# GpSimd makes the low parts of the logarithm behind its sixth product of a tile instead of behind its fifth

### Which function is being tuned?

```python
x_dbl = jnp.einsum('bld,ed->ble', u, x_proj_w)          # u = silu(conv(x @ W_u))
dt_in, Bmat = x_dbl[..., :1], x_dbl[..., 1:]
delta = jax.nn.softplus(dt_in * dt_w[:, 0] + dt_b)
A = -jnp.exp(A_param)
def step(h, inp):
    d_t, b_t = inp
    h = jnp.exp(A * d_t[..., None]) * h + d_t[..., None] * b_t[:, None, :]
    return (h, jnp.einsum('bdn,bn->bd', h, b_t))
y = (ys + u * D_param) * silu(z)
x = layernorm(x + y @ out_w.T + out_b)
# channel mixing: xr, xk mix each step with the one before
x = layernorm(x + sigmoid(xr @ W_r.T) * (relu(xk @ W_k.T) ** 2 @ W_v.T))
```

### What does the change do?

The split moves one place back in GpSimd's queue, behind product 5; nothing else changes.

```diff
             if live(c):
-                for p in range(5):
+                for p in range(6):
                     times_h(g, p)
             if 0 <= g + 2 < TILES:
                 split(g + 2)
             if live(c):
-                for p in range(5, 6):
+                for p in range(6, 6):
                     times_h(g, p)
```

### Where does the old version spend its time?

One profiled execution on the slowest core, in us unless ns is written; L12 is line 12 of the kernel. 1 busy time (PEld: TensorE's weight loads), 2 busy tenths in 40 slices (PEclk: granted clock), 3 DMA queues, 4 the chain that ended last, 5 costly groups with the idle time before them and its releaser, 6 DMA issues.

```text
span 3655.0 us, 52928 instructions; the slowest of 8 cores (3622.2 to 3655.0 us)
## 1 busy us (share of the span) xinstructions
PE 2785.1 (76%) x13728; PEld 1386.1 (38%) x13728; DVE 2815.5 (77%) x2864; ACT 2449.4 (67%) x3964; POOL 2699.0 (74%) x1224
## 2 busy tenths in 40 slices
PE   5446666879877798778877798678887698777876
PEld 2112222423543344433443345333444235432445
DVE  4656667878878788778788787878787787898855
ACT  4556666677767777577766776677775786676734
POOL 2566677878778877788777887787787787788840
PEclk9667777989989999989989898899998999988988
DMA  7877766656556555756565555655556565565550
GB/s 147 208 171 157 171 144 158 180 153 183 134 179 172 157 161 146 202 151 169 153 174 161 159 174 141 191 151 165 159 150 180 165 173 148 168 172 153 160 138 37
DMA packets 418997, 586.48 MB, mean 160 GB/s; under 512 B 42609, under 2 KB 331278, under 8 KB 409810
## 3 DMA queue, kind: packets, MB, share of 16 engines
q1 hardware_dynamic: 404370, 555.69, 54.5%
q0 software_dynamic: 14336, 27.40, 5.4%
HBM read 439.98 MB, written 180.88 MB: 170 GB/s over the span
## 4 chain that ended last, share of the span: by engine, by line
PE 35%; ACT 21%; DVE 13%; DMA 12%; issue 12%; POOL 4%; SPq 3%; ACTq 1%; DVEq 0%; POOLq 0%
PE p_d L649 23%; DVE s_hall L1365 11%; ACT s_dec L979 8%; PE p_Y L649 6%; PE p_e L649 5%; ACT L979 4%; DMA s_wkb<-wout_bf 4%; POOL s_hb L1563 3%; DMA s_xm<-wk 2%; DMA dl_rows<-s_sp 2%; DMA s_xm<-wr 2%; ACT s_u L1059 1%; POOL s_sp L1554 1%; ACT L1066 1%; DVE s_stat L1413 1%
## 5 line engine op out<-in xcount | busy, mean ns | idle before, releaser
L1563 POOL TENSOR_TENSOR s_hb<-s_hall,s_brep 128x1024 fp32r<-128x1024 f32 x1024 | 2397.0, 2362 | 626.4 <-DVE s_hall L1365 504.6
L1365 DVE TENSOR_TENSOR_SCAN s_hall<-s_dec,s_state,p_B 128x512 f32<-128x512 f32 x2032 | 2439.2, 1259 | 399.4 <-ACT s_dec L979 250.3
L979 ACT ACTIVATE s_dec<-p_e 128x1024 f32<-128x1024 f32 x1024 | 1046.8, 1022 | 736.3 <-PE p_e L649 676.4
L649 PE MATMUL p_Y<-s_hb,s_sel 128*128 128x512 f32 x2048 | 850.5, 507 | 158.4 <-POOL s_hb L1563 158.2
L649 PE MATMUL p_e<-s_x,s_wx 64*128 64x512 bf16 x2048 | 438.5, 421 | 482.1 <-ACT s_dec L979 447.5
L649 PEld LDWEIGHTS p_Y<-s_hb,s_sel 128*128 128x128 f32 x2048 | 390.6, 215 | 325.0 <-issue 269.4
L649 PEld LDWEIGHTS p_e<-s_x,s_wx 64*128 64x128 bf16 x2048 | 110.4, 94 | 875.6 <-issue 875.6
L1554 POOL TENSOR_TENSOR s_sp<-s_f,s_sp 128x1026 bf16<-128x1026 f32 x128 | 272.2, 2127 | 175.9 <-ACT s_sp L1017 175.8
L649 PE MATMUL p_d<-s_xbf,s_win 128*128 128x512 bf16 x896 | 296.2, 426 | 8.2 <-ACT s_u L1059 4.6
L649 PE MATMUL p_d<-s_xbf,s_wz 128*128 128x512 bf16 x1024 | 286.3, 389 | 10.1 <-ACT s_x1T L1125 10.0
L649 PE MATMUL p_d<-s_x1T,s_wkb 128*128 128x512 bf16 x896 | 250.5, 390 | 4.2 <-DMA s_wkb<-wk_bf 4.2
(11 more groups left out here) (133 smaller groups left out, 2790.0 us busy)
## 6 DMA issues: line engine op xcount, KB each, us to landing
s_x<-dl_rows SPq DMA_DIRECT2D x256, 512.0 KB, 7.3
dl_rows<-s_sp SPq DMA_DIRECT2D x128, 512.0 KB, 3.0
dl_rows<-s_sp SPq DMA_DIRECT2D x256, 256.0 KB, 3.5
s_wz<-win_bf SPq DMA_DIRECT2D x128, 256.0 KB, 8.8
s_wx<-wx_bf SPq DMA_DIRECT2D x128, 256.0 KB, 7.4
s_win<-win_bf SPq DMA_DIRECT2D x112, 256.0 KB, 4.4
s_wkb<-wk_bf SPq DMA_DIRECT2D x56, 512.0 KB, 7.5
s_wb<-wr_bf SPq DMA_DIRECT2D x28, 1024.0 KB, 8.2
```

Of the source, the lines that this page charges most:

```text
L649: return pe.matmul(out, lhsT, rhs, start=first, stop=last, skip_group_check=True)
L979: act.activation(flat(dec_of(P)), p_e[:], AF.Exp).then_inc(a_exp, 1)
L1365: dve.tensor_tensor_scan(out=h_of(g, p)[:, j, :], data0=dec_of(P)[:, j, :], data1=s_brep[g // KE % 2][:] if first else p_B[:], initial=s_s ...
L1563: pool.tensor_tensor(out=s_hb[P % 3][:], in0=h_of(g, p)[:], in1=s_brep[g // KE % 2][:].unsqueeze(1).to_broadcast([128, 2, TC]), op=OP.mult ...
```

### How long did it take before?

| what | before |
|---|---|
| time, median of 3 runs (lowest to highest) | 3769.52 us (3673.27 to 3794.04) |
| profiled execution: time / span of its slowest core | 3656.58 us / 3655.0 us |
| busy PE / DVE / ACT / POOL | 2785.1 (76%) / 2815.5 (77%) / 2449.4 (67%) / 2699.0 (74%) us |
| product L1563 on POOL, x1024 | 2397.0 us, mean 2362 ns; idle before it 626.4 us |
| split L1554 on POOL, x128 | 272.2 us, mean 2127 ns; idle before it 175.9 us |
| chain that ended last, by engine | PE 35%, ACT 21%, DVE 13%, DMA 12%, issue 12%, POOL 4%, SPq 3% |
| chain that ended last, by line | DMA s_wkb<-wout_bf 4%, POOL s_hb L1563 3%, DMA dl_rows<-s_sp 2%, POOL s_sp L1554 1% |
| load s_wb<-wr_bf / rows dl_rows<-s_sp, issue to landing | 8.2 us / 3.0 to 3.5 us (medians) |

### What was predicted before the run?

No engine is full; the loop of exponents, exponential and scan between TensorE's dense work paces each tile. 20 us less and 20 us more cancel, near the median of 3769.52 us: forecast 3765 us, range 3650 to 3795.

### Did it help?

New time over old: 1.031, so slower.

The change makes the kernel slower: the ratio to the kernel before is 1.031, 95% interval 1.025 to 1.038. The medians are 3780.27 us (4 runs, 3777.47 to 3819.36) against 3721.39 us (4 runs, 3655.12 to 3794.04). Ratios here come from runs in which the two halves of the chip were granted like clocks (two such runs each of the first two experiments), so they are not the quotients of such medians, and the lines of the first experiment are those of a core in the half that kept its clock.

What follows compares the result with a forecast made beforehand.

Steps and rivals of the forecast that it cites:

- The change swaps a split with a product.: In GpSimd's queue: no work is removed; a split of 2.15 us changes places with a product of 2.36 us.
- Cost on the loads of `wout`: SyncE's wout loads have no slack; TensorE waited for them 12 times, 12 x 2.36 = 28 us; 20 us counted.
- Cost only where the split had stood ready: There split and rows come 2.36 us later; tiles where it waited for ScalarE's cast, a third, pay nothing.
- The load of `s_wb` from `wr` has 2.5 us of slack and is just in time.: Behind the rows in SyncE's queue: lands near 1831.2, used at 1833.69, so still just in time when 2.36 us later.
- Gain of 20 us from products that end earlier.: One in eight of TensorE's waits for products (158.2 us in 175 times) would be product 5's: 20 us less.
- The strongest way to the other side: Slots 8 to 14: weight loads behind the rows lose their slack, 112 us, 3880 us, slower by 3%; slower had chance 0.05.

Runs made afterwards that it cites:

- the first two experiments: Change with GpSimd's transfers one product behind the split again: ratio 1.0189; kernel before with GpSimd's transfers right behind the split: 1.0142, both against the kernel before.
- the first experiment: The change, with product 6 made ahead of GpSimd's transfers, so one product again stands between split and transfers: ratio 1.0189 to the kernel before.
- its own control: Kernel before, with SyncE's loads of wout and some of wr, wk and wv issued ahead of the rows: ratio 0.9846 to the kernel before.

### Why was the prediction wrong?

The change made the kernel slower by 3.1% (ratio 1.031, 1.025 to 1.038); no change that can be told was forecast, at 3765 us. That the median, 3780.27 us, lies in the range of 3650 to 3795 us says nothing: the range was the spread of the runs before. The cause is DMA transfers, in two ways. The split's result, the rows of delta, is written to memory and read back by SyncE, whose one queue also issues the weight loads; GpSimd's own queue issues the load of the next chunk's x, and casts of weights in the first chunk, shortly behind the split. The greater part is lateness: in 13 of the 16 slots of a chunk the split comes 2.1 to 2.4 us later, and so do the rows and the weight loads behind them, for which TensorE then waits. With the late split and GpSimd's transfers kept one product away from it the kernel lost 1.89%; the same with most of the late weight loads put ahead of the rows lost 0.9% against its own control. The other part is that the load of x now goes out ahead of the last write of the rows, which were then read back some 11.5 us after that write instead of 4. With the split in its old place and only the load of x put right behind it the kernel lost 1.05%, with all of GpSimd's transfers there 1.42%. The two parts, 1.89% and 1.42%, make up the whole within their intervals.

- **"The change swaps a split with a product."** This step left something out, and no sum of the prediction has it. GpSimd's queue holds a third thing behind split and product, its own DMA issues. Product 5 was the 2.35 us between the split and the load of x; moved ahead, it left none. The lines of the load stood right below those of the change, and the trace of the kernel before had the load 1.21 us behind the last write of the rows, which was all the distance there was. These issues are the 1.42%.
- **Cost on the loads of `wout`: 12 waits x 2.36 us = 28 us.** The place was right, the size not: these waits grew from 82.7 to 124.2 us, those for the `wout` loads into the other buffer from 4.0 to 16.2 us, and in the tile behind the load of x one wait from 4.16 to 11.49 us, since the rows ahead of it took 7.6 us longer besides being late.
- **Cost only where the split had stood ready; the third of the tiles in which it waited for ScalarE's cast pays nothing.** Wrong. Besides the 13 slots the split came 6.5 us later in slot 3, where it does wait for the cast: the cast itself came later there. Of its 47 waits 22 were left; most of the others had been shorter than a product, many of them 0.2 to 0.5 us, and hid only that much of the delay.
- **The load of `s_wb` from `wr` has 2.5 us of slack and is just in time.** This step put the late weight loads at nothing and was read from one tile, which was one of the better ones: of the 21 such loads behind the rows 13 landed less than 2.36 us ahead of their first use in the kernel before. TensorE's wait for these loads went from 0.8 to 14.6 us, 9 times at most 3.6 us; with the late split alone the tiles of `wr` lost 22 us of span on the core read (15 us in the mean of four), and 2 us or less when those loads went ahead of the rows. The loads of `s_cd`, behind the rows as well, were not in the sum at all: 5.2 us of waits became 40.8.
- **Gain of 20 us from products that end earlier.** TensorE did wait less for products, by 60 us (158.2 to 98.2), but it was no gain. Nearly half of it fell from tile 4 to 5 (41.5 to 12.7 us in all chunks); there, in chunks 1 to 7, TensorE's waits for `s_cd` and for the exponential grew by 18.5 and 16.7 us in total, and the tile became 2.4 us longer each time, not shorter. No run separates what the earlier products alone would have brought.
- **The strongest way to the other side: slower by 3%, 3880 us, through weight loads that lose their slack.** This way is what happened for the greater part: the late split alone made 1.9%, and half of that went with most of these loads put ahead of the rows. That its 3% is also the measured 3.1% is luck. It charged 2 us to each of 7 slots x 8 chunks, while these loads are made in 7 chunks only and TensorE's waits for them grew by far less than 112 us; and the other part, the load of x among the rows, was in no sentence.

What stays open: the 0.9% that the late split still costs when the loads of `wout`, most of `wr`, three of `wk` and the first of `wv` go ahead of the rows. The profile puts it in the tile in which TensorE waits for the chunk's first loads of `s_cd`, behind the rows; no run moved that load.

### What carries over to other kernels?

Before moving an instruction, list what stands behind it in its own queue, DMA issues first, and what waits for it in the others: here one place decided the order of two transfers and the start of a whole queue of loads. A product that looks like work on a full engine may be the distance that keeps a transfer out of another's way. A load that lands just in time in one tile is a warning, not a comfort; look at it in all of them, and put loads that need not wait for a producer ahead of the transfer that does.

### What did the runs show of the hardware?

A shift of one issue by 2.3 us decided the time of a small transfer. In the kernel before the load of x (1024 KB) is issued between 0.2 us ahead of and 1.2 us behind the last 256 KB write of the rows, and the rows were read back 3.1 to 6.1 us after that write's issue; with the load 1.1 us or more ahead, in three kernels, 10.0 to 13.8 us after it (all cores, chunk 0 aside, 48 tiles of each kernel). The load itself took about as long either way (medians of 12.3 us before and 13.0 us after). In the fifth chunk of the kernel after, the load's queue moved 416 packets in 3 us and SyncE's 42, with half of the rows still to come; in the next 6 us it was 582 to 511.

The longer waits also showed in TensorE's clock. Two stretches of the kernel after, with the wait of 11.49 us in the second (length, then busy us of PE, PEld, DVE, ACT and POOL with their instructions, granted clock, DMA share, GB/s):

```profile
2008.00:2020.00 12.00, 9.48 (x59) 5.27 (x57) 10.47 (x12) 9.36 (x15) 11.17 (x5) 1.00 0.86 166
2020.00:2033.00 13.00, 1.51 (x8) 0.73 (x6) 5.14 (x5) 0.59 (x1) 7.05 (x4) 0.66 0.91 242
```

In the first TensorE was busy for 9.48 of 12 us at a granted clock of 1.00, the level of 2.4 GHz. In the second it was busy for 1.51 of 13 us and the granted clock was 0.66, so part of that stretch stood at the lower level of 1.2 GHz. How much of the 47 us that its matmuls took longer in all comes from such waits was not measured by itself.
